# In each slot of VectorE's order, the score mask is put ahead of squares, statistics and normalisations

**Profile.** The page is one execution under the profiler, slowest core; times in us unless marked ns, Lnnn a source line. Parts: engine busy times, 40 slices in busy tenths (PEclk is TensorE's granted clock), DMA queues, the critical chain, the costliest instruction groups (busy, mean ns, idle before and its releaser), DMA issues.

```text
span 2304.4 us, 61076 instructions
## 1 busy us (share of the span) xinstructions
PE 2199.3 (95%) x20149; PEld 1650.8 (72%) x20149; DVE 1791.4 (78%) x4619; ACT 1645.1 (71%) x4647; POOL 1487.8 (65%) x2570
## 2 busy tenths in 40 slices
PE   4779999999999999999999999999999999999887
PEld 3557777777777777777777777777777777777664
DVE  7887788877788777887788777888778887886764
ACT  3777777777677776777767776777767777777752
POOL 4456666776666676666667766667766666765553
PEclk8899999999999999999999999999999999999999
DMA  6333233223333323333332232332233233322211
GB/s 220 123 95 95 79 101 96 86 85 92 101 90 97 91 76 96 96 97 88 89 106 78 90 101 87 98 91 86 84 96 106 84 96 92 88 80 67 60 38 37
DMA packets 230587, 210.80 MB, mean 91 GB/s; under 512 B 34928, under 2 KB 170096, under 8 KB 229248
## 3 DMA queue, kind: packets, MB, share of 16 engines
q1 hardware_dynamic: 227584, 198.51, 29.2%
q10 hardware_dynamic: 2688, 8.39, 1.0%
HBM read 137.53 MB, written 67.17 MB: 89 GB/s over the span
## 4 chain that ended last, share of the span: by engine, by line
PE 80%; DVE 10%; issue 4%; ACT 4%; DMA 1%; POOL 1%; SPq 0%; DVEq 0%; POOLq 0%; ACTq 0%
PE Ab L634 19%; PE F L704 17%; PE F L731 13%; PE Cb L634 9%; PE Ob L624 7%; PE S L590 5%; PE Tb L606 5%; PE F L716 2%; DVE r L1298 2%; DVE yb L1253 1%; DVE turned L1182 1%; DVE Sm L1172 1%; DVE lnst L1191 1%; ACT Sm L852 1%; ACT PT L870 1%
## 5 line engine op out<-in xcount | busy, mean ns | idle before, releaser
L852 ACT ACTIVATE Sm<-Sm,nmax 128x384 f32<-128x384 f32 (+2 forms) x1024 | 585.2, 571 | 233.4 <-DVE nmax L1172 229.4
L870 ACT ACTIVATE PT<-Tb 128x384 f32<-128x384 f32 x896 | 438.8, 490 | 330.5 <-PE Tb L606 324.6
L1172 DVE CUSTOM_DVE_ANT_0 Sm<-S,mask,scales 128x384 f32<-128x384 f32 (+2 forms) x1024 | 566.4, 559 | 106.7 <-PE S L590 103.8
L704 PE MATMUL F<-x2T,t 128*128 128x256 f16 x4096 | 489.1, 272 | 0.0
L731 PE MATMUL F<-t,r 128*128 128x512 f16 x2048 | 483.0, 379 | 2.1 <-DVE r L1298 1.2
L704 PEld LDWEIGHTS F<-x2T,t 128*128 128x128 f16 x4096 | 398.0, 98 | 52.2
L634 PE MATMUL Ab<-xT,w_attn 128*128 128x256 f16 x2928 | 363.9, 274 | 4.3 <-DVE w_attn L1026 4.3
L1522 POOL TENSOR_SCALAR_AFFINE_SELECT PT<-PT 128x256 f32<-128x256 f32 x512 | 273.7, 539 | 112.5 <-ACT PT L870 110.9
L731 PEld LDWEIGHTS F<-t,r 128*128 128x128 f16 x2048 | 195.8, 97 | 199.4 <-ACT r L922 4.1
L590 PE MATMUL S<-QK 96*128 96x384 f16 (+2 forms) x1280 | 317.5, 281 | 19.8 <-DVE nmax L1172 17.1
L634 PEld LDWEIGHTS Ab<-xT,w_attn 128*128 128x128 f16 x2928 | 281.1, 98 | 54.2 <-issue 12.5
(11 more groups left out here) (199 smaller groups left out, 3333.4 us busy)
## 6 DMA issues: line engine op xcount, KB each, us to landing
QK<-qk_hop SPq DMA_DIRECT2D x768, 64.0 KB, 2.0
qk_hop<-qkp SPq DMA_DIRECT2D x128, 256.0 KB, 2.1
x<-in_x SPq DMA_DIRECT2D x64, 256.0 KB, 2.9
x_hop<-sq SPq DMA_DIRECT2D x256, 64.0 KB, 1.8
r<-x_hop SPq DMA_DIRECT2D x64, 256.0 KB, 2.7
out<-yb SPq DMA_DIRECT2D x64, 256.0 KB, 2.2
xa<-in_x SPq DMA_DIRECT2D x30, 512.0 KB, 3.7
xa<-in_xt SPq DMA_DIRECT2D x30, 512.0 KB, 4.7
```

The lines of the kernel that those rows point to most:

```text
L704: pe.matmul(Fb[b][:, half * STEP:(half + 1) * STEP], W["t1"][:, mc, k, :], x2T[:, part, k, :], start=(half == 0 and k == 0 and part == 0), ...
L852: act.activation(blk, blk, ACT.Exp, bias=nmax[:, hg % 2, j % 8:j % 8 + 1], scale=-1.0, accum_out=sums[:, hg % 2, j % 8:j % 8 + 1]).then_in ...
L870: act.activation(PT[:, tile % NPT].rearrange("p b n -> p (b n)"), Tb[:, 0:WIN], ACT.Exp, bias=1.0, scale=c_score).then_inc(M["T_exp"], 1)
L1172: v.tensor_tensor_reduce(Sm[:, j % NSM, c0:WIN], Sb[j % 2][:, c0:WIN], W["mask"][:, c0:WIN], W["c"][:, 3:4], 3e38, ALU.add, ALU.min, nmax[ ...
```

**Old kernel.**

| what | value |
|---|---|
| time, median of 3 runs | 2307.67 us (2306.02 to 2308.38) |
| the profiled execution: its time | 2306.12 us |
| the profiled execution: its span | 2304.4 us |
| PE, DVE, ACT, POOL busy | 2199.3, 1791.4, 1645.1, 1487.8 us |
| mask on DVE (L1172) | 1024 times, 566.4 us, mean 559 ns |
| `square_lo` on DVE (L1298) | 256 times, 220.8 us, mean 863 ns |

**Task.**

```python
x = x + layernorm(attention(layernorm(x)))   # 16 heads of 32, window of 256 keys back
x = x + layernorm(ffn(layernorm(x)))         # 512 -> 2048 -> 512
```

**Patch.** The call of `masked_scores` moves up in the body of DVE, from behind `c_norm` to behind `qk_hi`. In each slot it now stands behind the operations that empty banks and ahead of `z_rest`, `z_last`, `square_lo`, the statistics, the normalisations and `b_turn`.

```diff
                     for t, p, (hg, w) in due(it, QK_SLOT, s, 2, 2, QK_EARLY, 2):
                         if w == 1:
                             qk_hi(t, hg)
+                    if it.has(0):
+                        masked_scores(it.t, it.p, s)
                     for t, p, _ in due(it, Z_SLOT, s, 2, -1):
                         z_rest(t)
...
                     for t, p, (i, piece) in due(it, FF2_SLOT, s, 4, -1):
                         if piece == FF2_PIECES - 1:
                             c_norm(t, i)
-                    if it.has(0):
-                        masked_scores(it.t, it.p, s)
                     for t in prologue(it, {SECOND_X: 1}, s, 0):
```

**Outcome.** Faster: a run takes 0.94% less time than it did.

| | median | runs |
|---|---|---|
| before | 2308.03 us | 4 (2306.02 to 2308.67) |
| after | 2286.05 us | 4 (2284.39 to 2286.45) |

The ratio is 0.9906, 95% interval 0.9892 to 0.9920: faster by 22 us, 18 to 25 by the interval. The forecast was 2292.0, range 2284 to 2303. The profiled execution of the kernel after took 2285.86 us with a span of 2284.1, so the two profiles differ by 20.3 us.

What follows compares the result with a forecast made beforehand. TensorE, busy 95% of the span, was taken as the bound, leaving only stalls to win. Profiled 2306.1 less 15.6 is 2290.5; with runs' median 1.6 above that execution, the forecast was 2292.0 us, range 2284 to 2303.

Steps and rivals of the forecast that it cites:

- term (1): Masks come earlier on DVE, so TensorE's stalls at the scores of slots 28 and 30 go: 15.6 us won.
- The gain is 23 x (0.59 + 0.09): Stalls of 0.59 at slot 30 and 0.09 at slot 28, in 23 wide iterations: 15.6 us.
- everything else that DVE makes is ready in time: In 400 to 2000 us, TensorE was taken to wait for no DVE product but the mask's result.
- 24.6 us of weight loads: Whole-span waits of TensorE's weight loads for nmax, 33 of them, taken as the most an earlier mask can give.
- So nothing follows the removed stalls closer than 0.3 us: Slot 31 is next: it wants slot 29's mask at 313.41, which ends at 313.09 even if unmoved.
- Term (2): Work behind the mask comes later by one mask (0.6 us); its users have cover, so cost zero, up to 6 us.
- Both rivals that let it run late: z late in slot 12: stall moves there, mostly 2298 to 2303 (0.12), or net slower, 2314 (0.09).
- Nothing is won: DVE's backlog in slots 26 to 30 is merely passed on to slot 31 or a square: 2307 to 2308, chance 0.15.
- Term (3): ScalarE's exponentials start earlier; the 4.6 us wait on the query activation could shrink but is left in.
- some 12 in the 23 iterations: Part of TensorE's 17.1 us of mask waits ascribed to wide iterations; the remainder was placed in the prologue.

Runs made afterwards that it cites:

- only_28: Kernel before, with the mask early in slot 28 alone: 2292.94 us, ratio 0.9938 to the kernel before.
- only_26_28: Kernel before, with the mask early in slots 26 and 28 alone: 2286.40 us, ratio 0.9911 to the kernel before.
- sq_behind: Kernel before, with the mask moved ahead of square_lo alone: 2300.64 us, ratio 0.9970 to the kernel before.
- stats_behind: Kernel before, with the mask ahead of statistics, normalisations and b_turn but behind z and square_lo: 2287.04 us, ratio 0.9910 to the kernel before.
- late_26_30: Changed kernel, with the mask back at the end of its slot in slots 26 to 30: 2306.25 us, ratio 0.9996 to the kernel before.
- z_first: Changed kernel, with z_rest and z_last put back ahead of the mask: 2285.89 us, ratio 0.9907 to the kernel before.

**Why the prediction was right, and by how much it was off.**

The direction, the place and the mechanism were right, and the range held the time, 6 us under the forecast. The term (1) was too small: 15.6 us forecast, 20.0 found (23 x 0.87). That 20.0 comes so near to the 20.3 between the profiles is partly luck: by the stretches above, the start lost some 2.4 us more than 0.87 in each wide iteration would have it, and the end gave some 2.6 more.

- *"The gain is 23 x (0.59 + 0.09)".* Both stalls went: only_28 took the 0.59, slot 26 another 0.24, the rest 0.04. The missing 0.19 us is TensorE waiting for ScalarE, which late masks had held up. In slot 29 it is 0.13, at the Tb bank (start of scores to start of Tb 309.66 to 311.27, 1.61 before; 311.08 to 312.56, 1.48 after). In slot 27 it is 0.05, and there the Tb bank had been free for 1.4 us. The FFN's output matmul (L731) waits for its bank F, which ScalarE's activation L922 empties. Here it is before, with the exponentials of slot 25 ahead of the activation:

```profile
304.12 0.62 ACT L852 ACTIVATE Sm<-Sm,nmax 128x384 f32<-128x384 f32 x1 [0.31 <-DVE nmax L1172]
...
304.74 0.82 ACT L922 ACTIVATE r<-F,c 128x256 f32<-128x256 f32 x2
...
305.61 1.90 PE L731 MATMUL F<-t,r 128*128 128x512 f16 x8
```

  The bank comes free at 304.74 + 0.82 = 305.56 and the matmul starts 0.05 behind that. After, L922 starts at 305.86 and takes 0.84, so the bank is free at 306.70, and the matmul starts at 307.13. In the median wide iteration it starts 0.43 behind slot 27's scores in before, only_28, only_26_28 and sq_behind (0.42 or 0.43), and 0.38 in after, stats_behind and late_26_30. The first four have slot 25's mask behind the statistic of that slot, the others ahead of it. That it is this mask among the early ones is read from ScalarE's rows (the 0.31 us above) and was not tried alone. This is the part of the gain that slots 26 to 30 don't have. I had written that "everything else that DVE makes is ready in time". It was late, with ScalarE in between. The rows for it stood in the list of before, under weight loads (PEld Tb, 4.5 us, 18 times, as many as TensorE's waits for `nmax` beside it, and PEld F L731, 2.2 us, 14 times), and I read only TensorE's matmul waits beyond `nmax`. This is the step that failed. It also means that the 24.6 us of weight loads waiting for `nmax` were no upper end of the gain, as I took them to be: the waits at the banks Tb and F are not among them, though the gain stayed below it all the same.
- *Slot 26.* I set its scores at 305.18; that is slot 27's matmul. The scores of slot 26 were long done, and the mask, predicted 0.5 us behind slot 27's scores, stood 0.13 ahead of them (306.62 against 306.75), held by the shift's transposes only. The misreading cost nothing, since 0.09 was all there was at S of slot 28.
- *"So nothing follows the removed stalls closer than 0.3 us".* Right: slot 29's mask ends 0.8 ahead of slot 31's scores in the table. sq_behind shows that this was the next danger, and what it looks like when it comes: 0.38 us in each wide iteration and a little in the narrow ones.
- *Term (2), costed at nothing.* Right. No new wait on DVE's products appeared in 400 to 2000 us. `z_last` in iteration 17, after:

```profile
1208.28 0.62 DVE L1172 CUSTOM_DVE_ANT_0 Sm<-S,mask,scales 128x384 f32<-128x384 f32 x1 [0.55 <-PE S L590]
...
1208.82 0.47 DVE L1291 SCALAR_TENSOR_TENSOR z<-z_m,zsel,z_r 96x256 bf16<-96x256 bf16 x1
```

  with slot 12's scores at 1207.78 and the user of `z` at 1210.02. It starts 1.04 us behind the start of slot 12's scores (forecast 1216.2 - 1215.03 = 1.17), takes 0.47 (forecast 0.48) and leaves 0.73 of cover. Both rivals that let it run late are off. Two readings behind this term were wrong and cost nothing. The row of 0.48 at 2221.39 was not one with GpSimd idle: a masking (L1522) ran there from 2221.18 to 2221.59, and `z_last` ended 0.28 behind it. And before, it ended 0.29 behind the subtraction (1216.12 against 1215.83), not "a little under 0.48". That 0.48 was still the right length is luck; the one `z_last` of the kernel after that had GpSimd idle took 0.47.
- *"Nothing is won", the backlog passed on.* Wrong, for the reason given: what TensorE is owed there are masks. The groups show what DVE paid (before, then after):

```profile
L1172 DVE CUSTOM_DVE_ANT_0 Sm<-S,mask,scales 128x384 f32<-128x384 f32 (+2 forms) x1024 | 566.4, 559 | 106.7 <-PE S L590 103.8 <-issue 1.3 <-ACT Sm L852 0.3
L1298 DVE TENSOR_TENSOR r<-sq,r 128x512 f16<-128x512 f32 x256 | 220.8, 863 | 56.6 <-ACT r L930 32.0 <-POOL sq L1539 23.4
```

```profile
L1172 DVE CUSTOM_DVE_ANT_0 Sm<-S,mask,scales 128x384 f32<-128x384 f32 (+2 forms) x1024 | 572.2, 561 | 219.6 <-PE S L590 212.5 <-ACT Sm L852 1.0 <-issue 0.7
L1298 DVE TENSOR_TENSOR r<-sq,r 128x512 f16<-128x512 f32 x256 | 207.9, 813 | 11.4 <-POOL sq L1539 11.4
```

  It waits 109 us more for scores ahead of masks and 45 us less ahead of squares; in 400 to 2000 us no wait of TensorE for the mask came of it.
- *Term (3), ScalarE's waits left in, the prologue not counted.* Right that the query activation's wait would stay (4.6 us in 23 before, 4.8 in 24 after). The start gave nothing (0.7 us lost in the profiles); the last two iterations and the drain gave 4.3 us, of which some 1.7 is the 0.87 of two wide iterations; where the rest comes from stays open. The "some 12 in the 23 iterations" is too high: 23 waits of 0.41 are 9.4.

**What to carry to other kernels.**

When a queue in order serves one consumer that is the bottleneck, put ahead what that consumer waits for next, and look for the one or two slots where it counts: here 2 of 32 masks made the gain but for 0.05 us of 0.87, and 27 gave nothing that the time shows. Read the weight loads' waits and the start-to-start distances beside the matmuls' waits: a late result also comes back through a third engine's queue, and the matmuls' rows showed 0.2 us where 0.37 was to be had. The weight loads' rows err the other way (0.44 where 0.37 was to be had, 10.5 us in 24; 0.62 at slot 30, 11.7 in 19, where it was 0.59), so the two together enclose it. And price what is moved past by what will stand beside it afterwards, not by its duration now.

**What the runs showed of the hardware.**

**DVE beside GpSimd.** I took the DVE operations of the kernel before that started, in 400 to 2000 us, while a GpSimd tensor operation of over 0.9 us ran. All 24 `z_last` and 29 `b_norm` ended 0.28 or 0.29 us behind that operation's end. So did 17 of 23 `c_norm`, and the other 6 ended 0.28 behind the next GpSimd operation, which followed at once. All 61 `square_lo` ended 0.55 or 0.56 behind, though there were between 0.12 and 1.19 us of GpSimd's operation left when they started. 19 `y_norm`, 18 of which started some 0.1 us ahead of such an operation, ended 0.28 behind it too. Alone `c_norm` took 0.55 (kernel after), the square 0.69. In the same company the mask (135 times, median 0.61, alone 0.61) and the block transpose (23 times, 0.70, alone 0.70) kept their lengths, and so did the statistics in the kernel after (24 times, 0.69). So the choice of what stands beside GpSimd is free for some operations and costs up to 1.0 us for others. The Trainium skill (SBUF - State Buffer, "SBUF: two separate sides") has the lock for the whole instruction; by the constant 0.28 behind GpSimd's end the trace agrees, where a shared bandwidth would have made the lengths go with the overlap. For `z_last` and the square, which have two SBUF inputs, that is the section's case; for the normalisations, with one, it asks for a two-port mode, and no row shows the mode. The constant is less than the operation's length alone (0.28 against 0.47 to 0.55, 0.55 against 0.69), so a part of the recorded length is not held up. DVE's busy time fell by 53 us though it executes the same instructions: `b_norm` took 18 us less, `z_last` 18, the squares 13. z_first gives the 18 of `z_last` back and shows that those were worth nothing by themselves.

**A pipelined engine hides small stalls.** A matmul starts 0.16 us before the modelled end of the one ahead. A stall of that size leaves no wait in the row: the 0.09 at slot 28 and the 0.13 at slot 29 were in no PE wait of the lists, and the 0.59 at slot 30 stands as 0.41. Measured by leaving the waits out, they were worth what the start-to-start distances said: 0.59 in only_28, 0.87 in all.
